# Stack loads moved one group earlier, and single scores in the first group of a round, in a one-core language-model tower

## The chip, the cores and the metric

One core of a Trainium2 chip. The metric is device time in microseconds of one execution; lower is better. Three timed runs of the kernel before are shown, and one profiled execution.

## What is computed

The reference embeds 8 sequences of 512 tokens (width 128), runs eight layers of convolutions over them, adds a differential attention with eight heads of width 16, and adds a mixture of 64 experts with six picks a token. The change is in the attention:

```python
q1, k1, q2, k2 = heads(x @ Q1_w.T), heads(x @ K1_w.T + K1_b), heads(x @ Q2_w.T), heads(x @ K2_w.T + K2_b)
a1 = softmax(einsum('bhqd,bhkd->bhqk', q1, k1) / scale)
a2 = softmax(einsum('bhqd,bhkd->bhqk', q2, k2) / scale)
attn = a1 - lam.reshape(1, H, 1, 1) * a2
o = einsum('bhqk,bhkd->bhqd', attn, v)
```

The two softmaxes are the two maps (0 and 1). Each needs the greatest score of every query ahead of its exponentials.

## The kernel before, in words

Three stages follow one another: the tower (convolutions), the attention, the experts. The attention works through the eight sequences ("batches") as a pipeline. `run` (L613) goes through rounds t = 0 to 9, each with four groups g of 16 slots u; a group is two heads of one batch. In round t, step (t, g):

- "M": PE makes 16 tiles of plain scores (128 queries by 512 keys) of batch t, group g, from the three leading terms of the split operands (L772), into three banks `ps_m` in turn; DVE takes the negated maximum of each row (L1225).
- "Mprev": the maxima of the group before are turned on PE (L800, slot 3), split into two bf16 rows by DVE (slots 3 and 4, `rows_ready`), stored to memory by SyncE (L671) and loaded back into the stacks as two more rows (L674).
- "X": the group before that, two steps back, gets its exact scores less the maxima (L787), ScalarE makes the exponentials (L955), and PE multiplies by the values (L747). At slot 0 of X, PE waits at L778 for the maxima of that group (`rows_loaded`).
- "F": the projections of batch t + 1 are made, split in three bf16 parts each (ScalarE, GpSimd) and written by `keep_parts`. Other steps finish batches t - 1 and t - 2 (norm, router, scatter of rows by GpSimd).

A stack holds six terms of an operand in bf16, 16 partitions each, for all heads. There are four of them for a batch, j = 0 to 3: queries and keys of map 0, queries and keys of map 1; and two sets of four, used by batches in turn. Operand j travels in two steps, both on SyncE's queue: `keep_parts(b, j)` (L628) waits for the parts and stores them, 384 KB, to memory (semaphore `stored[j]`); `load_stack(b, j, par)` (L634) waits for this store (L635) and for the set to be free (L638), and issues six loads of 128 KB (L641, `loaded[j]`).

SyncE's order in round t: in every group first the maxima of the group before (wait for `rows_ready` at L668, store at L671, wait for the store at L672, two loads at L674). Then, in group 1, stores 0 and 1 of batch t + 1; in group 2, store 2, loads of stacks 0 and 1, store 3; in group 3, loads of stacks 2 and 3. SyncE works in order: what stands behind a wait is issued behind it.

PE's order: slot by slot, first the scores of M, then the one of X, then the rest. M's scores come in pairs at even slots, one of map 0 (rows 0 to 47 of the array) and one of map 1 (rows 64 to 111), given by `scores_at` (L596). The very first group, (0, 0), takes them one by one, eight of map 0 and then eight of map 1, and waits for stacks 0 and 1 at slot 0, for 2 and 3 at slot 8. In the other rounds PE waits for all four stacks at slot 0 (L759 to L761). DVE's column of the maximum follows `scores_at` too (L1224).

```python
def load_stack(b, j, par):
    sp.wait_ge(stored[j], 16 * b + 16).then_inc(sp_passed, 1)
    ...
    for k in range(TERMS):
        ...
        sp.dma_start(stack[par][j][...], dram["parts"][j, part]...).then_inc(loaded[j], 16)
```

Of the kernel before, what the change touches and what calls it, by code (L numbers as in the profile page):

```python
# [426 lines left out]
TERMS = 6  # L427
# [12 lines left out]
def term_row(m, k):  # L440

    return k * HD if m == 0 else (64 + k * HD if k < MAX_TERMS else (k - MAX_TERMS + 1) * HD)
# [32 lines left out]
def attention(nc, io, X, H2, Z2, picks, picked, dram, consts, consts_in, passed, over):  # L475
# [7 lines left out]
    with ExitStack() as ctx:  # L483
# [3 lines left out]
        def sem(name):  # L487
            return ctx.enter_context(nc.semaphore(name))
# [100 lines left out]
        loaded = [sem(f"loaded{j}") for j in range(4)]  # L589
# [5 lines left out]

        def scores_at(t, g, s):  # L596

            return (s // 8, s % 8) if (t, g) == (0, 0) else (s % 2, s // 2)

        def routed_to_slots(b):  # L600
            return not (isinstance(b, int) and b >= SPARSE)
# [4 lines left out]
        def has(t, g, stage):  # L606
            if not isinstance(t, int):
                return True
            n = 4 * t + g
            return {"F": t + 1 < B, "M": t < B, "Mprev": 0 <= n - 1 < 4 * B, "X": 0 <= n - 2 < 4 * B,  # L610
                    "Xprev": 0 <= n - 3 < 4 * B, "T": 0 <= t - 1 < B, "R": 0 <= t - 2 < B}[stage]

        def run(eng, step, first):  # L613


            first()

            for t in range(B + 2):
                for g in range(GROUPS):
                    step(t, g, t % 2)  # L620

        def at(t, g, back):

            return 4 * t + g - back, t + (g - back) // 4, (g - back) % 4, ((g - back) // 4) % 2

        @block.sync
        def _(sp):
            def keep_parts(b, j):  # L628
                sp.wait_ge(parts_ready, 4 * b + j + 1).then_inc(sp_passed, 1)
                if not (isinstance(b, int) and b == 0):  # L630
                    sp.wait_ge(loaded[j], 16 * TERMS * b).then_inc(sp_passed, 1)
                sp.dma_start(dram["parts"][j].rearrange("a p t -> p a t"), parts[:, j % 2]).then_inc(stored[j], 16)

            def load_stack(b, j, par):  # L634
                sp.wait_ge(stored[j], 16 * b + 16).then_inc(sp_passed, 1)  # L635
                if not (isinstance(b, int) and b < 2):

                    sp.wait_ge(smm_done, 4 * UNITS * (b - 1)).then_inc(sp_passed, 1)  # L638
                for k in range(TERMS):
                    part = (Q_PART, K_PART)[j % 2][k]  # L640
                    sp.dma_start(stack[par][j][term_row(j // 2, k):term_row(j // 2, k) + HD],  # L641
                                 dram["parts"][j, part].rearrange("(d h) t -> d h t", h=HEADS)
                                 ).then_inc(loaded[j], 16)


            def first():
                keep_parts(0, 0)
                keep_parts(0, 1)
                load_stack(0, 0, 0)
                keep_parts(0, 2)  # L650
                load_stack(0, 1, 0)
                keep_parts(0, 3)
                sp.wait_ge(stack_cleared, 4).then_inc(sp_passed, 1)
                load_stack(0, 2, 0)
                load_stack(0, 3, 0)
                sp.wait_ge(consts_ready, 2).then_inc(sp_passed, 1)
                for p in range(2):
                    for j in (1, 3):
                        sp.dma_start(stack[p][j][MAXIMA_AT[j // 2]:MAXIMA_AT[j // 2] + 2].rearrange("a h (n c) -> a (h n) c", c=P),
                                     ones[0:KM - KT, :].unsqueeze(1).to_broadcast([KM - KT, HEADS * QT, P])  # L660
                                     ).then_inc(ones_rows, 16)

            def step(t, g, par):
                if has(t, g, "Mprev"):

                    n, b, gg, flip = at(t, g, 1)
                    p = par ^ flip
                    sp.wait_ge(rows_ready, n + 1).then_inc(sp_passed, 1)  # L668
                    if not (isinstance(n, int) and n == 0):
                        sp.wait_ge(rows_loaded, 32 * n).then_inc(sp_passed, 1)  # L670
                    sp.dma_start(dram["rows"].rearrange("a u t -> u a t"), mp[:]).then_inc(rows_stored, 16)  # L671
                    sp.wait_ge(rows_stored, 16 * n + 16).then_inc(sp_passed, 1)  # L672
                    for m in range(MAPS):
                        sp.dma_start(stack[p][2 * m][MAXIMA_AT[m]:MAXIMA_AT[m] + 2, 2 * gg:2 * gg + 2, :],  # L674
                                     dram["rows"][:, 8 * m:8 * m + 8, :].rearrange("a (h q) t -> a h (q t)", h=2)
                                     ).then_inc(rows_loaded, 16)
                if has(t, g, "F"):
                    if g == 1:
                        keep_parts(t + 1, 0)
                        keep_parts(t + 1, 1)  # L680
                    if g == 2:
                        keep_parts(t + 1, 2)
                        load_stack(t + 1, 0, 1 - par)
                        load_stack(t + 1, 1, 1 - par)
                        keep_parts(t + 1, 3)
                    if g == 3:
                        load_stack(t + 1, 2, 1 - par)
                        load_stack(t + 1, 3, 1 - par)

            run(sp, step, first)  # L690

        @block.tensor
        def _(pe):
# [39 lines left out]
            def step(t, g, par):  # L733
# [16 lines left out]

                for u in range(UNITS):
                    if has(t, g, "M"):
                        if (t, g) == (0, 0):
                            if u % 8 == 0:
                                for j in (0, 1) if u == 0 else (2, 3):
                                    pe.wait_ge(loaded[j], 16 * TERMS * (t + 1))
                            slots = (u,)
                        else:
                            if g == 0 and u == 0:  # L759
                                for j in range(4):  # L760
                                    pe.wait_ge(loaded[j], 16 * TERMS * (t + 1))  # L761
                            slots = (u, u + 1) if u % 2 == 0 else ()
                        if slots:
                            m = 4 * UNITS * t + UNITS * g + slots[-1]
                            if m >= 3:
                                pe.wait_ge(max_ready, m - 2)
                        for s in slots:
                            m = 4 * UNITS * t + UNITS * g + s
                            mp_, i = scores_at(t, g, s)
                            h, q = 2 * g + i // 4, i % 4  # L770
                            r = 64 * mp_
                            pe.matmul(ps_m[m % 3][:], stack[par][2 * mp_][r:r + MAX_TERMS * HD, h, q * P:(q + 1) * P],  # L772
                                      stack[par][2 * mp_ + 1][r:r + MAX_TERMS * HD, h, :], start=True, stop=True
                                      ).then_inc(mxmm_done, 1)
                    if has(t, g, "X"):
# [9 lines left out]
                        c, j = u // 4, u % 4  # L785
# [70 lines left out]
                    if has(t, g, "R"):  # L856
# [11 lines left out]
                        if (g, u) == (1, 4):  # L868
# [11 lines left out]
                            last.then_inc(rank_done, 1)  # L880

            run(pe, step, first)

        @block.scalar
# [255 lines left out]
        def _(dve):  # L1140
# [74 lines left out]
            def step(t, g, par):  # L1215
                pn, pb, pg, pf = at(t, g, 3)
                mn = at(t, g, 1)[0]
                for u in range(UNITS):
                    if has(t, g, "M"):
                        m = 4 * UNITS * t + UNITS * g + u  # L1220
                        dve.wait_ge(mxmm_done, m + 1)
                        if u == 0 and not (isinstance(t, int) and 4 * t + g < 2):
                            dve.wait_ge(nm_turned, mn)
                        col = 8 * scores_at(t, g, u)[0] + scores_at(t, g, u)[1]  # L1224
                        dve.tensor_reduce(nm[:, g % 2, col:col + 1], ps_m[m % 3][:], AX.X, ALU.max, negate=True  # L1225
                                          ).then_inc(max_ready, 1)
# [683 lines left out]
```

## Time and profile before

| | |
|---|---|
| timed runs, median (lowest, highest) | 1521.44 us (1521.37, 1525.14) |
| the profiled execution, its own time | 1522.44 us |
| its span in the trace | 1519.7 us |
| PE busy | 87% |
| DVE busy | 66% |
| ACT busy | 46% |
| first and last score matmul of L772 | 477.3 and 1040.8 us |

All times in the text are microseconds from the start of the span. PE is TensorE's matmuls, PEld its weight loads, DVE is VectorE, ACT ScalarE, POOL GpSimd, SP SyncE and SPq its queue of DMA issues; q1 is the queue of DMAs that SyncE issues, q0 the one of those that GpSimd issues. The attention stands roughly between 446 and 1080 us. In a timeline several like instructions are merged into one row (xN), the time is then that of all of them.

### The profile page before, as it was taken

How to read it: one execution, taken by the hardware profiler on the slowest of the kernel's cores; microseconds unless marked ns; L12 is line 12 of the kernel's file. 1: busy time of each engine (PE TensorE's matmuls, PEld its weight loads, DVE VectorE, ACT ScalarE, POOL GpSimd, SP SyncE). 2: the span in 40 equal slices, each digit the busy share in tenths (PEclk: the TensorE clock that was granted, in tenths of full speed). 3: DMA queues.
4: the chain of work that ended last, by engine and by line, in shares of the span. 5: the costliest groups of instructions: out<-in, count | busy, mean ns of one | idle time of the engine just before them, and what ended most of it. 6: DMA issues, size and time to landing. Idle time of an engine off the chain costs nothing. (4 is left out here: it accounts for less than half of the span.)

```text
span 1519.7 us, 26460 instructions
## 1 busy us (share of the span) xinstructions
PE 1323.6 (87%) x8628; PEld 799.5 (53%) x8628; DVE 1004.5 (66%) x2235; ACT 702.0 (46%) x1330; POOL 534.5 (35%) x607
## 2 busy tenths in 40 slices
PE   6999999999965869788787979698489999999994
PEld 5999999999951213222222323222246655544442
DVE  6566666666563658777786868685347775577775
ACT  3433443334422558666675757566244444322221
POOL 2221122111212212365666666546100000277774
PEclk9999999999975789998999989899689999999997
DMA  7950000000006435261717070700078888567798
GB/s 220 405 214 1 0 0 0 0 0 0 1 1 127 85 42 106 33 128 41 139 37 131 28 125 28 118 10 10 0 261 286 284 280 283 188 183 190 188 179 93
DMA packets 99820, 168.80 MB, mean 111 GB/s; under 512 B 20143, under 2 KB 61494, under 8 KB 96534
## 3 DMA queue, kind: packets, MB, share of 16 engines
q1 hardware_dynamic: 90518, 152.18, 35.8%
q0 software_dynamic: 9216, 15.58, 6.9%
q8 instruction: 41, 0.67, 0.2%
q14 instruction: 45, 0.37, 0.1%
HBM read 95.97 MB, written 74.97 MB: 112 GB/s over the span
## 5 line engine op out<-in xcount | busy, mean ns | idle before, releaser
L1225 DVE TENSOR_REDUCE nm<-ps_m 128x1 f32<-128x512 f32 x512 | 335.9, 679 | 126.7 <-PE ps_m L772 124.7
L955 ACT ACTIVATE ex<-ps_e 128x512 f32<-128x512 f32 x512 | 295.7, 599 | 173.4 <-PE ps_e L787 166.2
L1824 POOL DMA_INDIRECT got<-expert_out,idx x144 | 141.2, 981 | 260.5 <-DMA expert_out<-yt 216.9
L787 PE MATMUL ps_e<-stack 98*128 98x512 bf16 (+1 forms) x512 | 200.0, 402 | 13.5 <-ACT ex L955 11.5
L772 PE MATMUL ps_m<-stack 48*128 48x512 bf16 x512 | 111.0, 416 | 94.3 <-DMA stack<-parts_scratch 77.2
L209 PE MATMUL y<-conv_w,X 128*128 (+1 forms) x1536 | 183.3, 277 | 0.0
L209 PE MATMUL y<-conv_w,hidden 128*128 (+1 forms) x1536 | 182.0, 275 | 0.0
L209 PEld LDWEIGHTS y<-conv_w,X 128*128 128x128 f32 x1536 | 178.0, 193 | 0.0
L209 PEld LDWEIGHTS y<-conv_w,hidden 128*128 128x128 f32 x1536 | 176.6, 192 | 0.0
L161 POOL TENSOR_TENSOR X<-X,gb 128x512 f32<-128x512 f32 x64 | 66.4, 1038 | 306.0 <-PE y L209 306.0
L1082 POOL DMA_INDIRECT dispatched<-R,sidx x144 | 142.9, 993 | 65.3 <-issue 50.8
L368 DVE TENSOR_REDUCE sumsq<-sq 128x4 f32<-128x512 f32 x128 | 87.6, 685 | 98.3 <-ACT sq L268 98.3
L787 PEld LDWEIGHTS ps_e<-stack 98*128 98x128 bf16 (+1 forms) x512 | 48.3, 98 | 188.8 <-ACT ex L955 125.7
L747 PE MATMUL ps_o<-ex,Vx 128*32 128x512 f32 x1024 | 142.9, 631 | 2.6 <-ACT ex L955 0.7
L268 ACT ACTIVATE sq<-y 128x512 f32<-128x512 f32 x128 | 76.4, 597 | 143.6 <-PE y L209 143.6
L772 PEld LDWEIGHTS ps_m<-stack 48*128 48x128 bf16 x512 | 25.7, 94 | 187.3 <-issue 109.7
L1683 ACT ACTIVATE act_g<-pg 128x512 f32<-128x512 f32 x66 | 39.4, 597 | 132.5 <-PE pg L1601 132.5
L380 DVE TENSOR_TENSOR z_tower<-y,rstd 128x512 f32<-128x512 f32 x128 | 88.5, 691 | 7.4 <-DVE rstd L374 0.3
L169 PE MATMUL t<-ident_t,z_tower 128*128 128x128 f32 x544 | 81.5, 273 | 4.1 <-DVE z_tower L362 2.3
L273 ACT ACTIVATE std<-sumsq,eps_tower 128x4 f32<-128x4 f32 x128 | 38.0, 297 | 98.8 <-DVE sumsq L368 98.8
L1651 ACT ACTIVATE xT<-px 128x384 f32<-128x384 f32 x128 | 56.0, 488 | 56.0 <-PE px L1561 55.9
L1703 DVE TENSOR_TENSOR hid<-pu,act_g 128x384 f32<-128x384 f32 x64 | 35.5, 555 | 70.1 <-ACT act_g L1657 70.0
(214 smaller groups left out, 1973.1 us busy)
## 6 DMA issues: line engine op xcount, KB each, us to landing
dispatched<-zrow SPq DMA_DIRECT2D x48, 512.0 KB, 5.4
stack<-parts_scratch SPq DMA_DIRECT2D x192, 128.0 KB, 7.6
rows<-dispatched SPq DMA_DIRECT2D x32, 768.0 KB, 5.2
expert_out<-yt SPq DMA_DIRECT2D x32, 768.0 KB, 3.8
gates_spread<-dense_gates SPq DMA_DIRECT2D x128, 128.0 KB, 3.6
parts_scratch<-parts SPq DMA_DIRECT2D x32, 384.0 KB, 2.8
wgu<-in_experts_gu SPq DMA_DIRECT2D x64, 128.0 KB, 2.1
wdn<-in_experts_down SPq DMA_DIRECT2D x64, 64.0 KB, 1.9
```

Of the source, the lines that this page charges most:

```text
L169: last = pe_.transpose(dst[:, q * P:(q + 1) * P], src[:, q, :], ident[:])
L209: last = pe_.matmul(ps_y[c % RING][:, q, :], src[:, s, q * P + t:q * P + t + P], W[:, layer, n, t, :], start=(t == 0), stop=(t == TAPS - 1))
L268: act.activation(sq[:, c % 2, :], ps_y[c % RING][:].rearrange("p q d -> p (q d)"), ACT.Square).then_inc(sq_ready, 1)
L368: dve.tensor_reduce(sumsq[:, c % RING, :], sq[:, c % 2, :].rearrange("p (q d) -> p q d", q=QT), AX.X, ALU.add).then_inc(sumsq_ready, 1)
L380: dve.tensor_tensor(z[:, c % RING], ps_y[c % RING][:], rstd[:, c % RING, :].unsqueeze(2).to_broadcast([P, QT, D]), ALU.mult).then_inc(z_re ...
L747: last = pe.matmul(ps_o[32 * j:32 * j + 32, :], Vx[p][:, c, 2 * gg + j % 2, :], ex[:, 4 * (c % 2) + j, :], start=(c == 0), stop=(c == QT - 1))
L772: pe.matmul(ps_m[m % 3][:], stack[par][2 * mp_][r:r + MAX_TERMS * HD, h, q * P:(q + 1) * P], stack[par][2 * mp_ + 1][r:r + MAX_TERMS * HD, ...
L787: pe.matmul(ps_e[u % 2][:], stack[p][2 * m_ + 1][0:K_ROWS[m_], h, c * P:(c + 1) * P], stack[p][2 * m_][0:K_ROWS[m_], h, :], start=True, st ...
L955: act.activation(ex[:, 4 * (c % 2) + u % 4, :], ps_e[u % 2][:], ACT.Exp, scale=float(HD) ** -0.5).then_inc(exp_done, 1)
L1082: pool.indirect_dma_start(dram["rows_x"], bass.IndirectOffsetOnAxis(ap=sidx[:, q, k:k + 1], axis=0), R[par][:, q, :], None, bounds_check=E ...
L1225: dve.tensor_reduce(nm[:, g % 2, col:col + 1], ps_m[m % 3][:], AX.X, ALU.max, negate=True).then_inc(max_ready, 1)
L1824: pool.indirect_dma_start(got[m % NG][:, k, :], None, dram["rows_y"], bass.IndirectOffsetOnAxis(ap=idx[:, m, k:k + 1], axis=0)).then_inc(g ...
```

## The change

`load_stack(t + 1, 2, ...)` is issued in group 2, directly behind the loads of stacks 0 and 1 and ahead of the fourth store; `load_stack(t + 1, 3, ...)` in group 2 as well, directly behind the fourth store, which it waits for. Group 3 keeps only the maxima. In the first group of every round the scores are taken one by one, map 0 in slots 0 to 7 and map 1 in slots 8 to 15, and PE waits for stacks 0 and 1 at slot 0 and for stacks 2 and 3 at slot 8, as the very first group did already.

```diff
         def scores_at(t, g, s):
-            return (s // 8, s % 8) if (t, g) == (0, 0) else (s % 2, s // 2)
+            return (s // 8, s % 8) if g == 0 else (s % 2, s // 2)
...
                         keep_parts(t + 1, 2)
                         load_stack(t + 1, 0, 1 - par)
                         load_stack(t + 1, 1, 1 - par)
+                        load_stack(t + 1, 2, 1 - par)
                         keep_parts(t + 1, 3)
-                    if g == 3:
-                        load_stack(t + 1, 2, 1 - par)
                         load_stack(t + 1, 3, 1 - par)
...
                     if has(t, g, "M"):
-                        if (t, g) == (0, 0):
+                        if g == 0:
                             if u % 8 == 0:
                                 for j in (0, 1) if u == 0 else (2, 3):
                                     pe.wait_ge(loaded[j], 16 * TERMS * (t + 1))
                             slots = (u,)
                         else:
-                            if g == 0 and u == 0:
-                                for j in range(4):
-                                    pe.wait_ge(loaded[j], 16 * TERMS * (t + 1))
                             slots = (u, u + 1) if u % 2 == 0 else ()
```

## Rows read from the trace of the kernel before

**Rows 1.** The page, its first lines: span, and busy time of the engines

```profile
span 1519.7 us, 26460 instructions
...
PE 1323.6 (87%) x8628; PEld 799.5 (53%) x8628; DVE 1004.5 (66%) x2235; ACT 702.0 (46%) x1330; POOL 534.5 (35%) x607
```

**Rows 2.** The tile `stack`: one user of it, and an idle time (us, times)

```profile
L772 PE MATMUL ps_m<-stack x512: 385/387/631, 477.3 to 1040.8; 48*128 48x512 bf16 x171
...
  DMA stack<-parts_scratch: 77.2, 9
```

**Rows 3.** Timeline of PE: start, us, operation, xcount, [idle before <-releaser]

```profile
477.32 1.97 PE L772 MATMUL ps_m<-stack 48*128 48x512 bf16 x4 [8.17 <-DMA stack<-parts_scratch]
...
487.34 4.36 PE L772 MATMUL ps_m<-stack 48*128 48x512 bf16 x8 [5.07 <-DMA stack<-parts_scratch]
...
547.37 0.61 PE L772 MATMUL ps_m<-stack 48*128 48x512 bf16 x2 [10.41 <-DMA stack<-parts_scratch]
...
688.66 0.61 PE L772 MATMUL ps_m<-stack 48*128 48x512 bf16 x2 [9.94 <-DMA stack<-parts_scratch]
689.20 1.04 PE L787 MATMUL ps_e<-stack 98*128 98x512 bf16 x2
...
694.72 0.61 PE L772 MATMUL ps_m<-stack 48*128 48x512 bf16 x2
...
705.94 0.39 PE L772 MATMUL ps_m<-stack 48*128 48x512 bf16 x2
```

**Rows 4.** Windows of 2 us: busy time by engine, PEclk, DMA share, GB/s

```profile
682.00:684.00 2.00, 0.00 (x0) 0.00 (x0) 0.00 (x0) 0.00 (x0) 1.43 (x2) 0.50 0.82 105
684.00:686.00 2.00, 0.00 (x0) 0.00 (x0) 0.00 (x0) 0.00 (x0) 0.97 (x1) 0.50 1.25 186
```

**Rows 5.** Timeline of SyncE's DMA issues, one round

```profile
655.58 0.38 SPq L632 DMA_DIRECT2D parts_scratch<-parts  x1
656.14 5.58 SPq L641 DMA_DIRECT2D stack<-parts_scratch  x12
661.90 0.38 SPq L632 DMA_DIRECT2D parts_scratch<-parts  x1
668.70 0.32 SPq L671 DMA_DIRECT2D maxima_scratch<-mp  x1
673.69 0.53 SPq L674 DMA_DIRECT2D stack<-maxima_scratch  x2
674.40 5.42 SPq L641 DMA_DIRECT2D stack<-parts_scratch  x12
696.40 0.32 SPq L671 DMA_DIRECT2D maxima_scratch<-mp  x1
697.83 0.53 SPq L674 DMA_DIRECT2D stack<-maxima_scratch  x2
```

**Rows 6.** DMA packets and queues, 664 to 666, 668 to 670, 670 to 672

```profile
DMA packets 64, 0.26 MB, mean 131 GB/s; under 512 B 32, under 2 KB 32, under 8 KB 32
q1 hardware_dynamic: 64, 0.26, 103.2%
...
DMA packets 205, 0.28 MB, mean 138 GB/s; under 512 B 39, under 2 KB 181, under 8 KB 197
...
q0 software_dynamic: 203, 0.43, 60.1%
q1 hardware_dynamic: 303, 0.26, 37.4%
```

**Rows 7.** Timeline of SyncE's DMA issues, the first pass and two rounds

```profile
463.03 3.17 SPq L641 DMA_DIRECT2D stack<-parts_scratch  x6
466.33 0.38 SPq L632 DMA_DIRECT2D parts_scratch<-parts  x1
...
472.48 8.15 SPq L641 DMA_DIRECT2D stack<-parts_scratch  x12
...
516.26 5.64 SPq L641 DMA_DIRECT2D stack<-parts_scratch  x12
...
532.18 0.53 SPq L674 DMA_DIRECT2D stack<-maxima_scratch  x2
...
586.14 5.83 SPq L641 DMA_DIRECT2D stack<-parts_scratch  x12
...
601.57 0.53 SPq L674 DMA_DIRECT2D stack<-maxima_scratch  x2
```

**Rows 8.** Timeline of PE at full clock

```profile
997.09 0.60 PE L787 MATMUL ps_e<-stack 98*128 98x512 bf16 x2
997.94 0.39 PE L772 MATMUL ps_m<-stack 48*128 48x512 bf16 x2 [0.25 <-DVE nm L1225]
998.26 0.39 PE L787 MATMUL ps_e<-stack 112*128 112x512 bf16 x1
```

**Rows 9.** Windows behind the release (columns: PE, PEld, DVE, ACT, POOL, PEclk, DMA, GB/s)

```profile
690.00:692.00 2.00, 2.00 (x8) 0.41 (x11) 2.00 (x8) 1.95 (x4) 0.00 (x0) 0.50 0.00 0
...
694.00:696.00 2.00, 1.87 (x8) 0.60 (x6) 0.89 (x3) 1.26 (x3) 1.89 (x3) 0.70 0.01 4
696.00:698.00 2.00, 1.79 (x12) 0.46 (x12) 2.00 (x8) 1.76 (x4) 2.00 (x4) 1.00 0.02 4
688.66:707.80 19.14, 18.09 (x94) 6.29 (x94) 15.28 (x47) 12.31 (x23) 12.84 (x20) 0.83 0.01 2
```

**Rows 10.** Waits between 688.66 and 707.8 (total us, times, longest)

```profile
PEld ps_m L772 <- DVE nm L1225: 2.6, 4, 0.8
```

**Rows 11.** The page, DMA issues: KB each, median us to landing

```profile
parts_scratch<-parts SPq DMA_DIRECT2D x32, 384.0 KB, 2.8
```

## The prediction

> **What bounds the kernel now.** I read the page first: of the 1519.7 us span (the profiled execution took 1522.44 us, the three timed runs 1521.44 us in the median, so the sum below is made against 1522.44 and 1.0 us is taken off at its end), PE is busy 87% and DVE 66% [rows 1]. That average doesn't say what one round of the attention is worth, so I went on to the tile `stack`, the only one that the diff's loads write. There PE's matmuls of L772 wait 77.2 us, in nine waits, for DMAs that fill the stacks [rows 2]. Two of the nine, 8.17 and 5.07 us, are in the very first group, which the change leaves alone [rows 3]. The other seven, one at each start of a round, make 77.2 - 8.2 - 5.1 = 63.9 us, 9.1 us each (two of them stand in rows 3: 10.41 and 9.94). In the middle of them, near 684 us, nothing runs on PE, DVE or ACT, and the DMA engines are as good as full [rows 4]. So a whole round waits for the transfers, and the question is which transfer would end last with the new order.
>
> **The DMA queue is the resource.** One round of SyncE's issues [rows 5]: the third part's store at 655.58, twelve loads (stacks 0 and 1) from 656.14, the fourth part's store at 661.90, the maxima's store at 668.70, the maxima's loads at 673.69, twelve loads (stacks 2 and 3) from 674.40. PE resumes at 688.66 [rows 3]. Call 656.14 T. Between 664 and 666 queue q1 moved 0.26 MB at a 103% share: 32 packets of 8 KB, two loads of 128 KB (and 32 small ones, under 512 B), so about 1.03 us a load [rows 6]. The fourth store, issued at 661.90, is made of 1 KB packets. From 664 to 666 there is none of that size; from 668 to 670 there are 181 - 39 = 142, and q1 counts 303 packets in the next 2 us [rows 6]. It waited behind all twelve loads. The maxima's store behind it took 673.69 - 668.70 = 5.0 us where one on an empty queue takes 1.4 (696.40 to 697.83) [rows 5]. And in the first pass a store at 466.33, behind six loads only, has landed when the next loads go out at 472.48 [rows 7]. The queue works in the order of issue.
>
> **Part one: stack 2 ahead of the fourth store, stack 3 right behind it.** Removed is nothing; the same 24 loads and 4 stores of a round are issued. Moved: six loads (stack 2) ahead of the fourth store; six (stack 3) ahead of the next maxima's store and loads. What matters is what then stands behind them, on SyncE as well as in the queue.
> (a) Eighteen loads now stand ahead of the fourth store. Before, SyncE had passed both stores' landing at T + 17.5 [rows 5]; the fourth store itself lands just ahead of the maxima's, at about T + 17. Six more loads: 6 x 1.03 = 6.2 us, so T + 23.2.
> (b) Stack 3 reads what this store writes, and SyncE waits for it before it issues a thing. So stack 3 goes out from T + 23.2 to T + 26.0 (12 issues took 5.42 us, six 2.8) [rows 5]. Behind this waiting instruction stands the maxima's store, ready at T + 12.6 (668.70) [rows 5].
> (c) Twelve loads onto an empty queue took 688.66 - 674.40 = 14.3 us to PE's release; six take 14.3 - 6.2 = 8.1: stack 3 has landed at T + 31.3.
> (d) The maxima's store goes out at T + 26.1, stands behind stack 3, and is seen by SyncE at some T + 31.8. Its two loads, 0.53 us of issue [rows 5], land some 1.7 us later: the store's own 1.43 us on an empty queue, and 0.27 for the second issue. T + 33.5.
> (e) PE's first score of the round for the older group (L787, slot 0) waits for exactly these rows (L778), and in its order of instructions every later matmul of the round stands behind. Before, that was cleared at T + 32.5 (688.66). So the wait on the stacks becomes a wait on the maxima, and ends **1.0 us later**. The other rounds give the same: the round of 516.26 has its maxima's loads at 532.18 and PE's release at 547.37 [rows 3, 7], which by the same steps comes out 0.9 us later. Bounds: 3.3 us earlier a round if the maxima's store and loads don't queue behind stack 3 (T + 26.1 + 1.4 + 1.7 = T + 29.2), and 3.1 later if GpSimd's scatters on queue q0, which use the same engines [rows 6], stretch the longer queue once more by what they stretch it now between rounds (the maxima's loads go out at T + 15.4 in the round of 586.14, at T + 17.5 here [rows 5, 7]: 2.1 us).
> At slot 8 PE needs stacks 2 and 3: they landed at T + 31.3, ahead of slot 0, so this is no wait. Stores and loads that come later in the round are 15 us and more away, so nothing else is late on that queue.
>
> **Part two: the first group of seven rounds takes single scores.** Now two matmuls of L772, on rows 0 to 47 and 64 to 111, run together: a pair's record is 0.39 us at full clock, no more than one, while two of L787 take 0.60 [rows 8]. The score behind a pair starts 0.32 us after it at full clock (997.94 to 998.26), 0.54 us at half clock (688.66 to 689.20) [rows 3, 8]. The change makes 16 slots of 8: eight more a round.
> PE stops at 678.7 (688.66 - 9.94); the granted clock is 0.50 from 682 us on, 0.70 between 694 and 696, and 1.00 behind that [rows 4, 9]; slots 0 to 3 run at the lower of the two levels, 1.2 GHz. Score 0 needs stacks 0 and 1 alone and runs before the wait, so at the release L787 is first, 0.5 us sooner. Scores 1 to 3 cost 3 x 0.54 where one pair cost 0.54: +1.1. In slots 4 to 15 six more, 6 x 0.32 = 1.9 us if PE is what bounds. PE is busy 18.09 of 19.14 us there, DVE 15.28 [rows 9], so PE is nearer the bound. Against it: a pair waits for the reduction three scores before its later one, a single one only for its own, which gives DVE one more score in reserve; in that window L772's weights wait 2.6 us for DVE [rows 10]. Bounds -2.6 and +1.9; I take +0.6, a third of the upper one.
> The Trainium skill (TensorEngine Tiling (Array Packing), Key Properties) says that different tiles can run their matmuls in parallel, but also that changing the tiling mode drains TensorE. The 0.32 us above, where two of L787 lie 0.21 apart, agrees with such a drain; by this rule the eight more slots cost the whole 1.9 us, and the sum would be 9 us higher than by my 0.6.
>
> **Sum.** Per round +1.0 (release) - 0.5 + 1.1 + 0.6 = +2.2 us; seven rounds +15.4; 1522.44 + 15.4 = 1537.8, less 1.0 to the median of runs: **1537 us**. The likeliest case's own range: with the release 0 to +3.1 and part two -2.0 to +2.5 (-0.5 + 1.1, and -2.6 or +1.9), seven rounds are -14 to +39 at the very ends, 1507 to 1560.
>
> **Rivals.**
> *The maxima pass the loads (faster).* Place: the maxima's store and loads on q1 behind stack 3. For it: they are 8 and 4 KB among 128 KB loads. Against: now the same store waits 5.0 us behind loads. The release is 3.3 us earlier, part two +1.2: 7 x -2.1 = -15, **1507 us**. It decides from where the release comes more than 1.2 us earlier. The Trainium skill (DMA: Bandwidth & Descriptors, Queues, rings and completion order) has both sides: on an engine descriptors are consumed in ring order, yet "completion is not FIFO per issuing engine". The fourth store's packets behind the twelfth load agree with the first half. 15%.
> *The fourth store is not held up, and the wait goes.* If it landed 3 us after its issue, as the median store of L632 does [rows 11], stack 3 would go out at T + 12 and everything would have landed at T + 28 (the twelve more loads cost 12.4 us on the T + 15 or so of the first twelve), the maxima at T + 17 (store behind at most one load), while PE reaches the round at 678.7, T + 22.6. The 63.9 us go, and the half-clock start (slots 0 to 3 took 6.1 us, 688.66 to 694.72, where a third of the twelve behind takes 3.7 [rows 3]) gives back 7 x 2.3 = 16; part two takes 7 x 1.9 = 13 back: **1454 us**. Against it stand rows 6 and 7. 5%.
> *The two parts cancel.* If DVE's one more score in reserve is worth the 2.6 us of waits, part two is -2.0 a round and the release +1.0: -7, **1514 us**; with half of it, +2, 1523. 20% for this, most of it within 0.3% of no change.
> *The forecast.* 60%.
>
> **How the numbers follow.** A measurement of this kernel can tell about 0.3%, 4.6 us, from no change. Faster: 5 (the wait goes) + 13 of the 15 (the maxima pass) + 4 of the 20 (the parts cancel) = 22%. Same: 2 + 12 of the same two, and 1 of the forecast = 15%. Slower: 59 of the forecast and 4 = 63%. Range for 8 in 10: 1504 to 1556; outside are the case in which the wait goes (5), the lower end of the passing maxima (7), and releases and single scores both near their upper bounds (8).
>
> **What would show it.** In the changed profile: L772's waits for `stack<-parts_scratch` shrink to the first group's two, some 13 us; in their place seven waits of L787 of about 10 us for the maxima's load. SyncE waits 11 to 15 us a round at L635 for the fourth store, and the maxima's store of the third group goes out some 13 us after its rows are ready. Single L772 records in slots 0 to 15 of the first group, the next group starting 16 to 19 us behind the release. Wrong it would be if the fourth store landed within 5 us of its issue, or if PE ran on at T + 23 with the clock at 1.0.

## The result and the profile after

The changed kernel is 1.5% slower: 1546.4 us in the median of five executions (1534.67 to 1549.93) against 1522.88 us of the kernel before (five executions, 1521.37 to 1526.87), ratio 1.0147, 95% interval 1.012 to 1.0175. The prediction was 1537 us, range 1504 to 1556. (A ratio leaves out executions more than 1.5% above the fastest of their kernel, so for a kernel with a wide spread it lies below the ratio of the medians; in two experiments, the single scores with the fourth store first and those with before's wait, the profiled execution is among those left out.) The profiled execution is the shortest of the five, 1534.67 us with a span of 1532.7, 13.0 us over the span before. So the profile shows about half of the difference of the medians; the other half is in executions that were timed and not traced. Their mean granted clock is 0.914 to 0.919, where the profiled one has 0.926, and a second profile of the same kernel, below, shows what such time is made of.

The page of the changed kernel, span and engines (as [rows 1]):

```profile
span 1532.7 us, 26460 instructions
...
PE 1345.8 (88%) x8628; PEld 805.0 (53%) x8628; DVE 1009.4 (66%) x2235; ACT 704.6 (46%) x1330; POOL 534.9 (35%) x607
```

Who waited for the tile `stack` in the changed kernel: user, total us, times (as [rows 2]; L772 is now L768, L787 is L783):

```profile
  PE ps_e L783: 64.4, 7
...
  PE ps_m L768: 13.4, 2
```

The wait has changed its owner and not its size. The plain scores wait only in the first group, 13.4 us in two waits. In place of the other seven there are seven waits of the exact scores for the maxima, 64.4 us, where 63.9 us had been spent on the stacks.

SyncE's DMA issues in the round that answers to [rows 5]:

```profile
663.14 0.38 SPq L632 DMA_DIRECT2D parts_scratch<-parts  x1
663.70 8.41 SPq L641 DMA_DIRECT2D stack<-parts_scratch  x18
672.30 0.38 SPq L632 DMA_DIRECT2D parts_scratch<-parts  x1
686.16 2.62 SPq L641 DMA_DIRECT2D stack<-parts_scratch  x6
688.96 0.32 SPq L671 DMA_DIRECT2D maxima_scratch<-mp  x1
694.24 0.53 SPq L674 DMA_DIRECT2D stack<-maxima_scratch  x2
```

PE in the same round (as [rows 3]):

```profile
686.22 0.39 PE L768 MATMUL ps_m<-stack 48*128 48x512 bf16 x1
695.88 0.61 PE L783 MATMUL ps_e<-stack 98*128 98x512 bf16 x1 [9.28 <-DMA stack<-maxima_scratch]
696.42 0.60 PE L768 MATMUL ps_m<-stack 48*128 48x512 bf16 x1
696.96 0.61 PE L783 MATMUL ps_e<-stack 98*128 98x512 bf16 x1
697.50 0.61 PE L768 MATMUL ps_m<-stack 48*128 48x512 bf16 x1
698.04 0.61 PE L783 MATMUL ps_e<-stack 112*128 112x512 bf16 x1
...
702.29 0.39 PE L768 MATMUL ps_m<-stack 48*128 48x512 bf16 x1
702.61 0.39 PE L783 MATMUL ps_e<-stack 98*128 98x512 bf16 x1
```

With T = 663.70, the first load: the fourth store goes out at T + 8.6, stack 3 not before T + 22.5 (SyncE stood at L635; that wait is 89.5 us in the whole execution, in nine waits, where it was 4.6 us in two), the maxima's store at T + 25.3, their loads at T + 30.5, PE's release at T + 32.2. Over the seven rounds the release is 30.7 to 32.4 us behind T, mean 31.7, where it was 30.2 to 32.6, mean 31.4. Score 0 runs at 686.22, ahead of the wait, and from 695.88 on single scores and exact scores take turns.

The rest of the 13 us I read from the second turn of the maxima in a round (the matmul into `psB` from `nm`, in slot 3 of group 1), which closes the stretch with single scores. Before, it came 19.9 to 22.0 us behind the release; in the changed kernel 21.7 to 23.9 us in six rounds and 26.3 in one. Round by round the difference is 1.7, 5.5, 1.9, 2.6, 1.7, 2.8 and 2.0, together 18.2 us. The releases add 7 x 0.36 = 2.5. And something comes back: from the second turn of a round to the third, four rounds took 16.0 us before and take 14.4 now, -6.4. There ScalarE waited for GpSimd's residue (L923 for L1036, 10.0 us in six waits, now 2.9 in two), so I take it that GpSimd was late with its work and a slower first group lets it catch up. The sum is 14.3, the spans differ by 13.0.

The round with 5.5 us is the one after the release at 618.38. Windows of the changed kernel there and in the round of 695.88 (columns as in [rows 9]; the first number behind POOL's is the granted clock):

```profile
624.00:626.00 2.00, 2.00 (x8) 0.95 (x6) 0.82 (x3) 1.20 (x2) 2.00 (x4) 0.50 0.00 0
626.00:628.00 2.00, 2.00 (x5) 0.41 (x4) 1.80 (x6) 1.68 (x3) 0.64 (x1) 0.50 0.02 4
628.00:630.00 2.00, 2.00 (x9) 0.20 (x8) 0.97 (x3) 0.60 (x1) 0.00 (x0) 0.50 0.03 4
630.00:632.00 2.00, 2.00 (x13) 0.90 (x9) 1.39 (x6) 1.02 (x2) 0.21 (x1) 0.94 0.00 0
701.00:703.00 2.00, 2.00 (x10) 1.09 (x9) 1.26 (x3) 1.20 (x2) 1.99 (x3) 0.77 0.02 4
703.00:705.00 2.00, 2.00 (x12) 0.49 (x12) 2.00 (x6) 1.97 (x4) 2.00 (x4) 1.00 0.02 4
```

Behind 695.88 the clock is back at full within 7 us. Behind 618.38 PE works without a pause and is still granted 0.50 (1.2 GHz) nearly 12 us after the release.

### The profile page after: what moved, and what is told of

Read it like the earlier page. It is cut to its first block and busy times, and to the rows that moved or that the text cites. A ratio compares the mean times of both kernels' runs of the same rounds, so it can differ in the third digit from the quotient of the medians.

```text
span 1532.7 us, 26460 instructions
## 1 busy us (share of the span) xinstructions
PE 1345.8 (88%) x8628; PEld 805.0 (53%) x8628; DVE 1009.4 (66%) x2235; ACT 704.6 (46%) x1330; POOL 534.9 (35%) x607
## 5 line engine op out<-in xcount | busy, mean ns | idle before, releaser
L783 PE MATMUL ps_e<-stack 98*128 98x512 bf16 (+1 forms) x512 | 204.2, 403 | 71.7 <-DMA stack<-maxima_scratch 64.4
L783 PEld LDWEIGHTS ps_e<-stack 98*128 98x128 bf16 (+1 forms) x512 | 49.7, 98 | 231.3 <-ACT ex L951 103.5
L768 PE MATMUL ps_m<-stack 48*128 48x512 bf16 x512 | 134.1, 413 | 27.9 <-DMA stack<-parts_scratch 13.4
L768 PEld LDWEIGHTS ps_m<-stack 48*128 48x128 bf16 x512 | 30.6, 94 | 152.2 <-DVE nm L1221 83.4
```

What stands on the lines that cost most here:

```text
L783: pe.matmul(ps_e[u % 2][:], stack[p][2 * m_ + 1][0:K_ROWS[m_], h, c * P:(c + 1) * P], stack[p][2 * m_][0:K_ROWS[m_], h, :], start=True, st ...
```

## The experiments

Theory A after this reading: the release is set by the maxima, which SyncE can't issue before stack 3; what costs time is the single scores, and most of all that the granted clock stays at half for long behind some releases. The rival puts the loss on the queue and the moved loads.

**The changed kernel again** (no edit).

> The changed kernel once more. In its first profile (1534.67 us, the shortest of five executions; the others took 1545.9 to 1549.9) six of the seven rounds start with 5 to 7 us at a granted clock of 0.5 and one with 12 us, and that round is 2.5 us longer from release to second turn than the rest. Theory A (the spread between executions is the number of such rounds): in a slower execution several rounds have a half-clock start of about 12 us, some 2.5 to 4 us each, and the release still comes 31 to 32.5 us behind the first stack load in every round. Rival B (the queue: releases differ between executions): the granted clock is as in the first profile, and releases come 33 us or more behind the first load. Ratio to before 1.008 to 1.018 by either.

It took 1556.62 us in the median of six (1552.76 to 1566.42) against 1520.25, ratio 1.0236 (1.0202 to 1.0271). The profiled execution, 1566.42 us, has its first release of a round at 548.95. Its windows from there:

```profile
560.00:562.00 2.00, 2.00 (x7) 0.31 (x3) 0.60 (x1) 0.06 (x1) 0.00 (x0) 0.50 0.00 1
570.00:572.00 2.00, 2.00 (x5) 0.36 (x4) 1.42 (x4) 1.19 (x2) 0.00 (x0) 0.50 0.00 0
580.00:582.00 2.00, 2.00 (x11) 0.30 (x9) 1.29 (x2) 1.52 (x3) 0.79 (x1) 0.50 0.00 0
584.00:586.00 2.00, 1.66 (x9) 0.45 (x13) 1.97 (x4) 1.65 (x4) 0.00 (x0) 1.00 0.02 3
```

33 us behind the release the clock is still at half, with PE busy in every window. From release to second turn the seven rounds take 34.1, 23.6, 23.6, 33.3, 29.2, 24.1 and 27.9 us: four long ones, 5 to 12 us above the same rounds of the first profile. Together they are 195.8 us, against 165.3 in the first profile: 30.5 us more, and the spans (1563.5 and 1532.7) differ by 30.8. The waits at the release are 7.1 to 10.2 us. Six releases come 30.7 to 32.5 us behind T, as in the first profile, and one at T + 29.9, sooner than there. So these two executions differ in how many rounds the clock stays down, and for how long. The others were not traced, but their mean granted clock goes with their time (0.919 at 1545.9 us, 0.906 at 1564.84). Theory A had the kind of the cost right and its size (2.5 to 4 us a round) too small; the ratio came out above its range.

**Only the loads moved**; pairs, and the wait for all four stacks, as before.

```diff
                         load_stack(t + 1, 1, 1 - par)
+                        load_stack(t + 1, 2, 1 - par)
                         keep_parts(t + 1, 3)
-                    if g == 3:
-                        load_stack(t + 1, 2, 1 - par)
                         load_stack(t + 1, 3, 1 - par)
```

> Only the loads of stacks 2 and 3 moved; scores in pairs and the wait for all four stacks at slot 0, as before. Theory A (the release is set by the maxima behind stack 3, and the single scores are what costs most): the release comes 31.0 to 32.5 us behind the first stack load, mean 31.7 against 31.4 before, so +0.4 us a round, +2 to +4 us in all, ratio 1.000 to 1.004. Rival B (the moved loads cost the 13 to 25 us): ratio 1.008 or more. Rival C (moved loads alone help, as stack 3 lands sooner): ratio under 0.995.

1519.51 us, ratio 0.9994 (0.9976 to 1.0011): nothing. The release (now of the first exact score) is 30.8 to 32.4 us behind T, mean 31.5, within 0.2 us of what theory A expected. PE's timeline shows both ends of the queue:

```profile
614.39 0.61 PE L771 MATMUL ps_m<-stack 48*128 48x512 bf16 x2 [6.57 <-DMA stack<-parts_scratch]
616.10 1.04 PE L786 MATMUL ps_e<-stack 98*128 98x512 bf16 x2 [1.09 <-DMA stack<-maxima_scratch]
```

T was 585.12. Stack 3 has landed at T + 29.3, the maxima at T + 31.0. The moved loads alone exchange a wait for one that ends at the same time.

**Only the single scores and the split wait**; loads where they were.

```diff
                         load_stack(t + 1, 1, 1 - par)
-                        load_stack(t + 1, 2, 1 - par)
                         keep_parts(t + 1, 3)
+                    if g == 3:
+                        load_stack(t + 1, 2, 1 - par)
                         load_stack(t + 1, 3, 1 - par)
```

(This one and the other diffs of kernels with single scores are against the changed kernel, those of kernels with pairs against the one before.)

> Only the single scores and the split wait (stacks 0 and 1 at slot 0, 2 and 3 at slot 8); loads issued where they were before. Theory A (what holds PE at slot 0 in the changed kernel is the maxima, late because they queue behind stack 3): here the maxima are in the stacks at about T + 18, stacks 0 and 1 as well, so PE goes on at T + 23 without a wait and meets stacks 2 and 3 (T + 31.4) at slot 8, after 7 to 8 us of work: a wait of 0 to 2 us a round where there were 9.1. Seven rounds give 50 to 64 us, the half-clock start goes too: 1455 to 1480 us, ratio 0.955 to 0.972. Rival B (single scores are costly as such, 2 us a round, and gain nothing without the early loads): ratio 1.005 to 1.01.

1490.44 us, ratio 0.9808 (0.9779 to 0.9838). Half of the change alone gains 30 us, since at slot 0 the maxima and stacks 0 and 1 are there, and slot 8 is where stacks 2 and 3 are needed. No wait of PE for a DMA is left at slot 0. The gain is smaller than theory A's range allowed. The round that begins shortly before 940 us shows what took its place:

```profile
947.05 0.37 PE L769 MATMUL ps_m<-stack 48*128 48x512 bf16 x1 [2.76 <-issue]
...
956.31 1.12 PE L696 MATMUL psC<-ident,R 128*128 128x128 f32 x4 [7.44 <-POOL R L1126]
957.36 0.60 PE L769 MATMUL ps_m<-stack 48*128 48x512 bf16 x1
```

Slot 8 still waits (2.76 us). The row names no releaser, but PE's program has only the stacks' semaphores there beside DVE's, and the twelve loads of stacks 2 and 3 go out at 932.6: with the 14.3 us that they took before they are there at 946.9. Slot 9 waits for GpSimd's rows R, 7.4 us here, as they stand behind scatters. And the long half clock is here too: one stretch with 12.7 us of PE work in it, and that wait for R.

**The fourth store ahead of stack 2**, else as changed.

```diff
                         load_stack(t + 1, 1, 1 - par)
-                        load_stack(t + 1, 2, 1 - par)
                         keep_parts(t + 1, 3)
+                        load_stack(t + 1, 2, 1 - par)
                         load_stack(t + 1, 3, 1 - par)
```

> The changed kernel with the fourth store issued ahead of the loads of stack 2 (stack 2 and 3 both behind it, all in group 2). Theory A (the changed kernel pays for SyncE's wait for a store behind eighteen loads: the queue runs dry between that store and stack 3): the store is seen landed at about T + 16, stack 3 is issued without a gap, the maxima's store goes out some 4 us sooner, and the queue never runs dry; release at T + 29.5 to T + 31 in place of T + 31.7: 1 to 2 us a round, ratio to before 1.000 to 1.010, below the changed kernel. Rival B (the maxima are late only because SyncE can't issue them): they go out at T + 20 in place of T + 25.3, so the release is 5 us earlier, ratio 0.975 to 0.99.

1526.72 us, ratio 1.0009 (0.9979 to 1.0038), with a wide spread (1509.5 to 1546.67). SyncE in the second round, and PE's release:

```profile
585.49 5.82 SPq L641 DMA_DIRECT2D stack<-parts_scratch  x12
591.49 0.38 SPq L632 DMA_DIRECT2D parts_scratch<-parts  x1
592.05 11.32 SPq L641 DMA_DIRECT2D stack<-parts_scratch  x12
603.56 0.32 SPq L671 DMA_DIRECT2D maxima_scratch<-mp  x1
609.91 0.53 SPq L674 DMA_DIRECT2D stack<-maxima_scratch  x2
```

```profile
611.55 0.39 PE L783 MATMUL ps_e<-stack 98*128 98x512 bf16 x1 [3.03 <-DMA stack<-maxima_scratch]
```

The release is 26.1 us behind T here, 26.1 to 30.2 over the seven rounds, mean 27.9: 3.9 us sooner than in the changed kernel, not 1 to 2. The maxima's store still waits 6.35 us in the queue (603.56 to 609.91), so it is no matter of issuing alone. Part of the gain is dead time of the queue. In the changed kernel, between the last packet of the fourth store and the first of stack 3, queue q1 stands empty for 1.5 to 1.9 us in every round (685.5 to 687.1 in the round shown above). The trace's DMA queues from 685 to 686, and from 686 to 687, where q1 has no packet:

```profile
q0 software_dynamic: 40, 0.08, 24.0%
q1 hardware_dynamic: 8, 0.01, 2.1%
...
q0 software_dynamic: 22, 0.07, 19.1%
```

With the store first no such gap is left there. Where the other 2 us or so of the 3.9 come from stays open. Yet the kernel is not faster than before, though its waits are 3.0 to 7.4 us in place of 9.1. Rival B had the maxima's store right (T + 18.1 to T + 20.5), but neither its release, 5 us sooner, nor its ratio came. Five of its seven rounds have the long half clock.

**The same order of loads with pairs.**

> The order of loads of the experiment before (fourth store ahead of stack 2, all in group 2), but scores in pairs and the wait for all four stacks at slot 0, as before. Theory A (it is the single scores behind a wait that keep the granted clock at 0.5 for long): the release comes 26 to 30 us behind the first stack load (31.4 before) in every round, 2 to 5 us sooner, and each half-clock stretch of the attention holds under 7 us of PE work; 1487 to 1505 us, ratio 0.977 to 0.99. Rival B (the half clock stays long for any early release): stretches with 15 us of PE work and more show here too, and the ratio is 0.995 or more.

1492.18 us, ratio 0.9807 (0.979 to 0.9825), as theory A expected, with no half-clock stretch above 6.7 us of PE work in these rounds. The release of the exact score comes 26.6 to 30.2 us behind T, mean 27.8, as with single scores; the two kernels differ in the single scores and the split wait, and by 2.0% (1.0009 and 0.9807), 31 us. Windows of the round in which PE goes on at 884.02:

```profile
886.00:888.00 2.00, 2.00 (x9) 0.29 (x9) 1.16 (x4) 1.42 (x3) 0.00 (x0) 0.50 0.10 33
888.00:890.00 2.00, 2.00 (x10) 0.30 (x10) 1.10 (x6) 0.68 (x2) 1.09 (x2) 0.50 0.00 0
890.00:892.00 2.00, 2.00 (x9) 0.98 (x7) 0.28 (x1) 1.04 (x2) 1.78 (x4) 0.50 0.01 4
892.00:894.00 2.00, 1.66 (x11) 0.49 (x13) 1.90 (x6) 1.73 (x5) 2.00 (x3) 1.00 0.01 1
```

That is the longest of the seven.

**Single scores with before's loads and before's wait.**

```diff
-                                for j in (0, 1) if u == 0 else (2, 3):
+                                for j in (range(4) if u == 0 else ()) if t else ((0, 1) if u == 0 else (2, 3)):
```

(and the loads of stacks 2 and 3 back in group 3.)

> Loads where they were before and the wait for all four stacks at slot 0 of each round, as before; only the scores of the first group are single. So the release is before's (31.4 us behind the first load) and the difference is the single scores alone. Theory A: rounds whose clock comes back after 5 to 6 us of work cost 1.5 to 2.5 us more than before; one to three rounds of an execution keep 0.5 for 12 us and more, at 3 to 12 us each: +15 to +40 us, ratio 1.010 to 1.026, with a spread between executions of 10 us and more. Rival B (long half-clock stretches come from the later maxima or the moved loads): ratio 1.005 to 1.011, spread as before, no long stretch.

1551.75 us (1534.26 to 1576.33), ratio 1.0161 (1.0121 to 1.0201). The loads, the waits (77.7 us in nine) and the releases are before's; the single scores alone make the whole loss, and the spread. In the profiled execution five of seven rounds keep half clock for 18 to 22 us of PE work, where theory A had expected one to three. Behind the release at 936.91:

```profile
941.00:943.00 2.00, 2.00 (x11) 0.28 (x4) 0.36 (x1) 0.00 (x0) 1.60 (x3) 0.50 0.00 0
949.00:951.00 2.00, 2.00 (x8) 0.45 (x5) 1.01 (x6) 0.57 (x1) 0.00 (x0) 0.50 0.00 0
957.00:959.00 2.00, 2.00 (x12) 1.34 (x8) 1.02 (x2) 0.60 (x1) 1.21 (x4) 0.54 0.00 0
959.00:961.00 2.00, 2.00 (x10) 0.80 (x9) 1.20 (x4) 0.84 (x2) 1.67 (x2) 1.00 0.10 33
```

**Loads spread over three groups, pairs.** Stack 0 follows the second store at the end of group 1, when its set has just become free; stack 1, the fourth store and stack 2 in group 2, stack 3 in group 3.

```diff
                     if g == 1:
                         keep_parts(t + 1, 0)
                         keep_parts(t + 1, 1)
+                        load_stack(t + 1, 0, 1 - par)
                     if g == 2:
                         keep_parts(t + 1, 2)
-                        load_stack(t + 1, 0, 1 - par)
                         load_stack(t + 1, 1, 1 - par)
                         keep_parts(t + 1, 3)
+                        load_stack(t + 1, 2, 1 - par)
                     if g == 3:
-                        load_stack(t + 1, 2, 1 - par)
                         load_stack(t + 1, 3, 1 - par)
```

> Pairs and the wait for all four stacks at slot 0, as before; the loads spread over three groups: stack 0 at the end of group 1, stack 1, fourth store, stack 2 in group 2, stack 3 in group 3 behind the maxima. Theory A (the queue needs some 25 us for the 24 loads, and any start 6 us sooner ends 6 us sooner): all has landed some 25 us behind the first load of group 2 in place of 31.4; the wait falls from 9.1 to about 2 to 4 us a round and half-clock stretches get shorter or vanish: 1465 to 1490 us, ratio 0.963 to 0.98. Rival B (stack 0's loads hold up the maxima of group 2, which its own scores need two groups later): new waits of PE for the maxima in group 3, ratio 0.99 or more.

1485.11 us, ratio 0.9765 (0.9744 to 0.9785). The waits are 2.1 to 5.5 us, released 22.2 to 25.1 us behind the first load of group 2. No new wait for maxima shows.

**The same with single scores and the split wait.**

> The same spread of loads with single scores and the split wait. Theory A: no wait at slot 0, and stack 3 (T + 25) is there at slot 8 (T + 30); no idle stretch is left at the start of a round, so the clock stays at 1.0 and single scores cost 1 to 2 us a round at most, but GpSimd's row (the transposed R, behind its scatters) becomes a wait in slot 9: 1460 to 1485 us, ratio 0.96 to 0.977, no better than pairs by more than 10 us. Rival B (singles cost more than the split wait gives): 5 us or more slower than the pairs.

1481.58 us, ratio 0.973 (0.9711 to 0.975). Slot 0 waits for no DMA. Six waits for GpSimd's R (1.3 to 4.8 us) stand in slot 9. Theory A had the ratio right and the clock wrong: it was to stay at 1.0, but two rounds have half clock with 20.7 and 13.2 us of work. The first begins behind a short wait for R:

```profile
875.46 0.66 PE L696 MATMUL psC<-ident,R 128*128 128x128 f32 x4 [1.33 <-POOL R L1126]
```

```profile
874.00:876.00 2.00, 0.67 (x5) 0.42 (x4) 0.53 (x1) 0.60 (x1) 2.00 (x3) 1.00 0.00 0
876.00:878.00 2.00, 2.00 (x12) 0.40 (x10) 1.02 (x3) 1.71 (x3) 1.82 (x5) 0.52 0.00 0
```

In three rounds ahead of it the same wait took 1.53, 1.37 and 1.34 us and left the clock at 1.0.

**The changed kernel with stack 3 back in group 3.**

```diff
                         keep_parts(t + 1, 3)
+                    if g == 3:
                         load_stack(t + 1, 3, 1 - par)
```

> The changed kernel with one line back: stack 3 is loaded in group 3 again, behind the maxima; stack 2 stays ahead of the fourth store, scores stay single, the wait stays split. Theory A (in the changed kernel slot 0 waits for the maxima, and these only because SyncE sits in front of them waiting for the fourth store and then loads stack 3): the maxima's store goes out when its rows are ready, T + 12.6, is seen at about T + 21, the maxima are loaded by T + 24, where PE comes at T + 22.6: a wait of 0 to 2 us at slot 0; stack 3 lands at about T + 30, about when slot 8 comes. 1478 to 1500 us, ratio 0.971 to 0.985. Rival B (the time is lost to single scores and the clock, whatever the maxima do): ratio 1.0 or more.

1494.22 us, ratio 0.9798 (0.9765 to 0.9831): that one line is worth 50 us and more against the changed kernel (ratios 0.9798 and 1.0147 or 1.0236 to before). The maxima's store goes out 12.6 us behind T (655.93, T = 643.37), their loads at T + 23.0, and the waits for them are 1.2 to 2.6 us in six rounds and none in the seventh. After one of these short waits the clock is lost all the same:

```profile
735.95 0.39 PE L784 MATMUL ps_e<-stack 98*128 98x512 bf16 x1 [1.58 <-DMA stack<-maxima_scratch]
```

```profile
744.00:746.00 2.00, 2.00 (x7) 0.41 (x10) 2.00 (x6) 1.52 (x4) 2.00 (x5) 0.50 0.02 4
760.00:762.00 2.00, 2.00 (x8) 0.41 (x10) 1.58 (x6) 1.19 (x2) 1.70 (x2) 0.50 0.20 66
768.00:770.00 2.00, 2.00 (x8) 0.35 (x11) 0.58 (x1) 1.12 (x3) 0.00 (x0) 0.50 0.00 0
771.00:773.00 2.00, 2.00 (x26) 0.88 (x22) 1.25 (x5) 1.20 (x3) 0.46 (x1) 1.00 0.00 0
```

**Stack 0 early, the rest in group 2, pairs.** As the pairs variant above, with stack 3 directly behind stack 2.

> Pairs and the full wait at slot 0; stack 0 at the end of group 1, stacks 1, 2 and 3 and the fourth store (behind stack 1) in group 2, nothing in group 3 but the maxima. Theory A (the queue's length in bytes decides once it never runs dry): all four stacks and the maxima have landed some 21 to 23 us behind the first load of group 2, where the variant with stack 3 in group 3 took 24.3; the wait falls from about 4 us a round to 0 to 2, and half-clock stretches mostly go: 1462 to 1480 us, ratio 0.962 to 0.974. Rival B (the maxima at the end of the queue come later than stack 3 did, and the wait becomes theirs): ratio 0.976 or more, as in the variant before or worse.

1479.63 us, ratio 0.9708 (0.9682 to 0.9734), the lowest of all, though its interval overlaps with that of the single scores with stack 0 early (0.9711 to 0.975). Who waited for the stacks in the whole execution, the first group's two waits among them:

```profile
  PE ps_m L771: 18.6, 5
...
  PE ps_e L786: 7.9, 5
```

The first group's two are 8.88 and 6.14, so 3.6 us are left on the stacks and 7.9 on the maxima, of 63.9. What is left of the ends of the rounds is GpSimd's R (2.6, 1.1, 4.8 and 2.1 us).

## Why the prediction was right, and where its steps missed

The sign held, and so did the mechanism of the wait: it moved to the maxima behind stack 3, at the same length. The greater part of the loss came from the single scores, and for the clock behind them the sum had no term; that the median still fell into the range is in part luck. The release was put too high, and 6.4 us came back where ScalarE had waited for GpSimd, which the sum did not have either. The second set of executions of the same kernel, 1556.62 us in the median, lies just outside the range of 1504 to 1556. By its own steps:

- *The queue works in order of issue, and SyncE waits for the fourth store.* Shown: stack 3 goes out at T + 22.5 (predicted 23.2), the maxima's store at T + 25.3 (26.1), their loads at T + 30.5, with 89.5 us of SyncE's waits at L635. Where stack 3 goes back behind the maxima, the wait and the loss go, and 30 us are gained besides.
- *The release, +1.0 us a round.* It was +0.4 (mean T + 31.7 against 31.4). In the round that the prediction works out I had let stack 3 land at T + 31.3 and the maxima at 33.5; with the loads alone moved they are there at T + 30.7 and T + 32.4 in that round (PE goes on at 686.49 and 688.16, T is 655.76), and in the changed kernel the maxima are there at T + 32.2.
- *Single scores, +1.2 us a round.* This is the term that was mis-sized. In rounds whose clock comes back as before it was 1.7 to 2.8. And it left out that the clock need not come back as before: I took the 5 to 7 us at half clock from [rows 4, 9] as given and priced single scores inside them. With single scores a stretch held up to 34.8 us of work. With before's loads and waits they cost 1.6% by ratio, 25 us, and 29.5 us by medians, where the term gave 8. In the changed kernel the medians differ by 23.5 us; less 2.5 for the releases that leaves 21 for the scores, with what came back already taken off. So the release was overestimated by 4 us in all, the scores underestimated by some 13, and the sum fell 9 us short of the median.
- *The bound of +1.9 and -2.6 for slots 4 to 15.* In rounds with the short half clock, 1.7 to 2.8 less the 0.6 for score 0 and slots 1 to 3 leaves 1.1 to 2.2, mean 1.5: nearer the upper bound, and twice above it, where I had taken a third of it. That is the side on which the Trainium skill's rule stood (TensorEngine Tiling (Array Packing), Key Properties: a change of tiling mode drains TensorE). The trace agrees so far that each single score is followed by the next exact score 0.32 us later at full clock (702.29 to 702.61 in the changed kernel), as a pair was. In rounds with a long half clock the bound didn't hold at all.
- *The rivals.* The maxima did not pass the loads: their store waits 5.3 us in the queue. The fourth store was held up. The two parts did not cancel: alone, one is zero and the other 25 to 30 us slower.
- *Not foreseen:* each half of the change has its own result, 0.9994 for the loads, 0.9808 for the scores with the split wait, and together they give 1.0147. The split wait needs nothing at slot 0 that before's loads had not brought by then; the moved loads put the maxima, which slot 0 does need, last in the queue. I read the split wait only inside the moved loads, and so missed that it would have gained 30 us without them.

## What to carry to other kernels

Before a load is moved up in a queue that works in order, list what is needed first by its use and see what now stands behind the load: here the maxima, a store of 8 KB and two loads of 4 KB, behind the 768 KB of a stack. A wait for a DMA on the issuing engine holds back everything behind it, and here it left the queue empty for 1.5 to 1.9 us a round; put other issues between a store and the load that reads it. Test the halves of a change one by one, and price an edit to TensorE's work behind a stall with the clock that it may keep down, not only with the clock that the old work had there.

## What the runs showed of the hardware

In windows of 1 us of the seven rounds that the change touches I summed PE's busy time in each unbroken stretch with a granted clock under 0.75. Five profiles with pairs (before, loads only, store first with pairs, the two with stack 0 early and pairs) have no stretch above 7.1 us of work. The seven with single scores have some in each: one of 11.6 us in the changed kernel, 18.8 to 34.8 in four rounds of its second profile, five rounds of 17.0 to 34.3 with the store first, five of 18.2 to 22.1 with the full wait, 12.7, 20.7 and 13.2, and 33.7 and 21.0 in the others. Behind the stall with which each begins PE's rows show it busy, at 1.2 GHz; only that of 12.7 us has a long wait inside. All twenty end within 9 us of the first pairs of group 1 or ahead of them. A stretch of 34 us began behind a stall of 1.58 us and one of 21 behind a stall of 1.33, while three stalls of 1.34 to 1.53 us in the same kernel as the latter lowered nothing, so a stall's length alone does not decide it.

This holds for these seven rounds and not for pairs everywhere. In the first round of the kernel before, where nothing of the change applies, the clock stays at 0.50 from PE's release at 487.34 to 514.3, with some 22 us of PE work, pairs from 492 on; PE has pauses of 0.5 to 0.8 us for DVE and ScalarE there. All twelve profiles have that stretch. What it is in the single scores that keeps the clock down was not tried apart, and stays open; so does why some releases of one execution are followed by a long stretch and others are not.
